# First attention: the causal constant of the maximum's diagonal blocks written by ScalarE instead of TensorE

**Profiler page.** How to read it: one execution, slowest core, us unless ns; L and a number is a source line. 1 busy time by engine, 2 the same in 40 slices (tenths; PEclk the granted TensorE clock), 3 DMA queues, 4 the chain that set the end, 5 groups by cost and what they waited for, 6 DMA issues and landing times. The chain is left out here.

```text
span 1928.7 us, 41802 instructions
## 1 busy us (share of the span) xinstructions
PE 1789.2 (93%) x11920; PEld 1328.8 (69%) x11920; DVE 1367.3 (71%) x3354; ACT 989.7 (51%) x1887; POOL 653.2 (34%) x825
## 2 busy tenths in 40 slices
PE   3999999999999999977999959999999999999997
PEld 2566665655665655546899947777777777777775
DVE  6888888888888888747734436666666666666665
ACT  1555555555555555535534425555555555555552
POOL 2222222222222222215766623333333333333311
PEclk9999999999999999979999979999999999999998
DMA  2561222122222122204623210000000000000000
GB/s 88 147 199 55 65 65 65 60 63 65 65 65 64 60 63 66 100 1 143 207 83 92 82 57 6 12 11 11 11 11 11 11 11 11 11 11 11 11 6 11
DMA packets 106335, 105.52 MB, mean 55 GB/s; under 512 B 13576, under 2 KB 76424, under 8 KB 106024
## 3 DMA queue, kind: packets, MB, share of 16 engines
q1 hardware_dynamic: 102184, 96.44, 16.7%
q0 software_dynamic: 4096, 8.40, 1.3%
HBM read 58.58 MB, written 46.14 MB: 54 GB/s over the span
## 5 line engine op out<-in xcount | busy, mean ns | idle before, releaser
L523 ACT ACTIVATE probs<-ps_b 128x512 f32<-128x512 f32 (+1 forms) x704 | 364.1, 561 | 347.0 <-PE ps_b L336 339.0
L639 DVE TENSOR_REDUCE neg_part<-ps_a 128x4 f32<-128x512 f32 x640 | 407.6, 684 | 29.4 <-PE ps_a L315 27.7
L778 POOL TENSOR_SCALAR_AFFINE_SELECT probs<-probs 128x512 f32<-128x512 f32 x256 | 163.8, 640 | 564.0 <-ACT probs L523 564.0
L315 PE MATMUL ps_a<-k_z,q_pk 128*128 128x512 f32 x640 | 314.1, 493 | 10.4 <-DVE neg_part L639 10.4
L336 PE MATMUL ps_b<-q_max,k_z 128*128 128x512 f32 (+3 forms) x1024 | 287.3, 336 | 6.4 <-ACT probs L523 5.8
L336 PEld LDWEIGHTS ps_b<-q_max,k_z 128*128 128x128 f32 x1024 | 182.7, 189 | 72.3 <-ACT probs L523 51.3
L352 PE MATMUL ps_o<-probs,v_pk 128*32 128x512 f32 (+3 forms) x2048 | 191.8, 447 | 0.0
L315 PEld LDWEIGHTS ps_a<-k_z,q_pk 128*128 128x128 f32 x640 | 123.0, 192 | 52.1 <-DVE neg_part L639 33.9
L1541 PE MATMUL ps<-xn,phi_k 128*128 128x130 f32 x1024 | 118.5, 276 | 0.0
L1541 PEld LDWEIGHTS ps<-xn,phi_k 128*128 128x128 f32 x1024 | 116.0, 191 | 0.1
L1398 POOL TENSOR_TENSOR qn_lo<-phi_q,qn_hi 128x512 fp32r<-128x512 f32 x64 | 93.8, 1476 | 61.6 <-ACT qn_hi L1641 60.4
(11 more groups left out here) (290 smaller groups left out, 3964.4 us busy)
## 6 DMA issues: line engine op xcount, KB each, us to landing
k_z<-k_scratch SPq DMA_DIRECT2D x256, 48.0 KB
q_pk<-q_scratch SPq DMA_DIRECT2D x256, 48.0 KB
k_scratch<-kq_hi SPq DMA_DIRECT2D x32, 256.0 KB, 2.9
q_scratch<-kq_hi SPq DMA_DIRECT2D x32, 256.0 KB, 3.1
x_sorted<-zeros SPq DMA_DIRECT2D x12, 512.0 KB, 4.7
x_in<-x_sorted SPq DMA_DIRECT2D x24, 256.0 KB, 2.8
y_sorted<-y_go SPq DMA_DIRECT2D x24, 256.0 KB, 2.4
k_scratch<-kq_lo SPq DMA_DIRECT2D x16, 256.0 KB, 2.9
```

Of the source, the lines that this page charges most:

```text
L315: pe.matmul(bank, q_pk[:, ga, s * P:(s + 1) * P], k_z[:, ga, :, kb * P:(kb + 1) * P], start=kb > s, stop=True, skip_group_check=True).then ...
L523: act.activation(probs[:, s % 2, h0:h0 + heads, 0:n], ps_b[score_bank(B_BANKS, UNITS, g, u)][:, 0:heads * n].rearrange("p (h c) -> p h c", ...
L639: dve.tensor_reduce(neg_part[:, ga % 2, s, :, kb], ps_a[score_bank(A_BANKS, BLOCKS, ga, k)][:].rearrange("p (h c) -> p h c", h=GH), AX.X, ...
L778: pool.affine_select(out=diag, in_=diag, compare_op=ALU.is_ge, fill=0.0, base=0, pattern=[[0, GH], [-1, P]], channel_multiplier=1).then_in ...
```

**Starting point.**

| | before |
|---|---|
| median of 3 executions | 1930.32 us (1928.18 to 1931.31) |
| the profiled execution's own time, and its span | 1930.41 us, 1928.7 us |
| TensorE (PE) busy | 1789.2 us, 93% |
| VectorE (DVE) busy | 1367.3 us, 71% |
| ScalarE (ACT) busy | 989.7 us, 51% |
| GpSimd (POOL) busy | 653.2 us, 34% |
| matmul of the constant, L313 | 256 of 387 ns |
| matmul of the maximum's scores, L315 | 640 of 493 ns |
| exponential, L523 | 704 of 561 ns |
| VectorE's reduction of a block, L639 | 640 of 684 ns |

**Reference program.**

```python
qkv = x @ w_qkv + b_qkv
q, k, v = jnp.split(qkv, 3, axis=-1)             # each to (B, 16, 512, 8)
scores = jnp.einsum('bhid,bhjd->bhij', q, k) * attn_scale
scores = jnp.where(j >= i, scores, -jnp.inf)
attn = jax.nn.softmax(scores, axis=-1)
out = jnp.einsum('bhij,bhjd->bhid', attn, v)
return out @ w_out + b_out
```

**Change tried.** The maximum's diagonal blocks no longer begin with a matmul of the constant. ScalarE copies the constant (float32, in SBUF, broadcast over the four heads) into the `ps_a` bank, after units 2, 5 and 7 for the diagonal blocks of rows 1, 2 and 3, and near the end of the step for row 0 of the next one. It waits for the reduction that frees the bank, and counts up `s_amask`; the block's matmul waits for that and accumulates onto what the bank holds, without a start flag. Before the first step TensorE writes each of the three banks once with start and stop flags. A semaphore of the setup is replaced to make room for the new one.

```diff
--- before.py
+++ after.py
@@ -57,6 +57,7 @@
 FIRST_BLOCK = [MAX_BLOCKS.index((s, s)) for s in range(NT)] + [BLOCKS]
 FIRST_UNIT = [next(u for u, t in enumerate(SCORE_TILES) if t[0] == s) for s in range(NT)] + [UNITS]
 PV_AFTER = (1, 3, 1, 0)
+MASK_AFTER = {2: 1, 5: 2, 7: 3}
 SPLIT_WEIGHTS = ("w_k0", "w_q0", "w_v0")
 LIMBS = 3
 LOW_LIMB = (1, 2)
@@ -192,7 +193,6 @@
         s_kq_out = sem("s_kq_out")
         s_set = sem("s_set")
         s_kz_zero = sem("s_kz_zero")
-        s_half_set = sem("s_half_set")
         s_bn, s_bn2 = sem("s_bn"), sem("s_bn2")
         s_veps1, s_rstd1, s_xn = sem("s_veps1"), sem("s_rstd1"), sem("s_xn")
         s_mx, s_xh, s_xl = sem("s_mx"), sem("s_xh"), sem("s_xl")
@@ -209,6 +209,7 @@
         s_veps2, s_rstd2, s_xn2 = sem("s_veps2"), sem("s_rstd2"), sem("s_xn2")
         s_n2ps, s_n2t, s_lgps, s_lg = sem("s_n2ps"), sem("s_n2t"), sem("s_lgps"), sem("s_lg")
         s_rank, s_run = sem("s_rank"), sem("s_run")
+        s_amask = sem("s_amask")
 
 
         STEP4 = GROUPS
@@ -309,9 +310,6 @@
 
                 s, kb = MAX_BLOCKS[k]
                 bank = ps_a[score_bank(A_BANKS, BLOCKS, ga, k)][:]
-                if kb == s:
-                    pe.matmul(bank, ident_b[:], mask_b[:].unsqueeze(1).broadcast_to([P, GH, P]),
-                              start=True, stop=False, skip_group_check=True)
                 pe.matmul(bank, q_pk[:, ga, s * P:(s + 1) * P], k_z[:, ga, :, kb * P:(kb + 1) * P],
                           start=kb > s, stop=True, skip_group_check=True).then_inc(s_a, 1)
 
@@ -325,7 +323,10 @@
                     if do_a and k < FIRST_BLOCK[s + 1]:
                         if k == 0:
                             wait(pe, s_kz[ga], ba, LOADS, LOADS, LOADS * NB)
-                        wait(pe, s_max, ba, BLOCK, read_before(A_BANKS, BLOCKS, ga, k), BLOCKS * STEPS)
+                        if k in FIRST_BLOCK:
+                            wait(pe, s_amask, ba, NT * STEP4, NT * ga + s + 1 + A_BANKS, NT * STEPS + A_BANKS)
+                        else:
+                            wait(pe, s_max, ba, BLOCK, read_before(A_BANKS, BLOCKS, ga, k), BLOCKS * STEPS)
                         block_score(ga, k)
                     if do_b:
                         if u == 0:
@@ -485,6 +486,9 @@
 
             pe.wait_ge(s_split, 11)
             pe.wait_ge(s_w, 16 * 9)
+            for bank in ps_a:
+                pe.matmul(bank[:], ident_b[:], mask_b[:].unsqueeze(1).broadcast_to([P, GH, P]),
+                          start=True, stop=True).then_inc(s_amask, 1)
             body(-2)
             pe.wait_ge(s_stage, 16 * (len(SPLIT_WEIGHTS) + GH))
             body(-1)
@@ -507,6 +511,14 @@
                     wait(act, s_proj, n, 2, i + 1, 2 * NB)
                     wait(act, s_kq_out, n, STORES, 0, STORES * NB)
                     act.activation(kq_hi[:, i, :], ps_m[i][:], ACT.Identity, bias=b_kq[:, i:i + 1]).then_inc(s_half, 1)
+
+            def mask_bank(b, g, s):
+
+                if exists(b):
+                    k = FIRST_BLOCK[s]
+                    wait(act, s_max, b, BLOCK, read_before(A_BANKS, BLOCKS, g, k), BLOCKS * STEPS)
+                    act.copy(ps_a[score_bank(A_BANKS, BLOCKS, g, k)][:].rearrange("p (h c) -> p h c", h=GH),
+                             mask[:].unsqueeze(1).broadcast_to([P, GH, P])).then_inc(s_amask, 1)
 
             def body(b):
                 for g in range(GROUPS):
@@ -523,6 +535,10 @@
                                 act.activation(probs[:, s % 2, h0:h0 + heads, 0:n],
                                                ps_b[score_bank(B_BANKS, UNITS, g, u)][:, 0:heads * n].rearrange("p (h c) -> p h c", h=heads),
                                                ACT.Exp, scale=HD0 ** -0.5).then_inc(s_exp, 1)
+                            if u in MASK_AFTER:
+                                mask_bank(*shifted(b, g, 2), MASK_AFTER[u])
+                            if u == (UNITS - 1 if g == 1 else UNITS - 2):
+                                mask_bank(*shifted(b, g, 3), 0)
                         bo, go = shifted(b, g, -1)
                         if s == 0 and exists(bo):
                             wait(act, s_pv, b, NT * STEP4, NT * g, NT * STEPS)
@@ -546,7 +562,7 @@
             act.wait_ge(s_split, 11)
             act.wait_ge(s_w, 16 * 9)
 
-            act.wait_ge(s_half_set, 1)
+            act.wait_ge(s_amask, A_BANKS)
             act.activation(rsum[:, 0:1], minus_half[:, 0:1], ACT.Exp).then_inc(s_tab, 1)
             body(-2)
             body(-1)
@@ -723,7 +739,7 @@
                                               pad[:, :, :, MAXROW_HI].bitcast(F32), ALU.subtract).then_inc(s_mcut, 1)
 
 
-            dve.memset(minus_half[:], -0.5).then_inc(s_half_set, 1)
+            dve.memset(minus_half[:], -0.5).then_inc(mem["own_dve"], 1)
             dve.memset(v_pk[:], 0.0).then_inc(s_set, 1)
             dve.memset(max_pad[:].bitcast(F32), 0.0).then_inc(s_set, 1)
             statistics(-2)
@@ -794,7 +810,6 @@
                             pool.tensor_tensor(rstd2[:, ds((b - 1) * NT, NT)], veps2[:], minus_half[:],
                                                ALU.pow).then_inc(s_rstd2, 1)
 
-            pool.wait_ge(s_half_set, 1)
             first_rstd(-2)
             for g in range(GROUPS):
                 for h in range(GH):
```

**Predicted.** TensorE's in-order queue was taken to set the pace, stalling on late exponentials. Per sequence 3 x 0.2 + 0.45 = 1.0 us, 16 us over 16 sequences, less 4 us for chains: 12 us, giving 1918 us, range 1890 to 1948.

**Effect.** New time over old: 1.0070, so slower.

| | before | after |
|---|---|---|
| median of 4 executions, same chip | 1929.25 us (1927.57 to 1931.31) | 1941.72 us (1940.59 to 1944.20) |
| the profiled execution's own time, and its span | 1930.41 us, 1928.7 us | 1944.2 us, 1942.5 us |

The kernel became slower: ratio 1.0070, 95% interval 1.0055 to 1.0086, some 13 us.

What follows compares the result with a forecast made beforehand.

Steps and rivals of the forecast that it cites:

- the step with the projections: One step in four of the first attention; more room on ScalarE, estimated to gain 0.45 us of the 0.96.
- the last two give back 0.48 us: Last two diagonal blocks of a step (rows 3 and 0): their constants leave TensorE, saving 0.48 us.
- an ordinary step: Three steps in four, without the projections: 0.3 us lost, 0.48 us given back, a gain of about 0.2 us each.
- allowance for such chains: Chains that now run VectorE, ScalarE, TensorE in the first attention: 4 us taken off the 16 us gain.
- The gain on TensorE: Constants removed at diagonal blocks: 256 at 0.24 us each, 0.96 us a step, 61 us over 64 steps.
- The burst of exponentials: ScalarE busy without pause, 413.80 to 417.16; copy after unit 2 delays units 6 and 7 0.55 us, net 0.3 lost.
- The other side: Copy behind late maxima holds back exponentials by VectorE's lag: 0.5 us lost a step, 32 us, 1962 us; slower 0.32.

**Why the prediction was wrong.**

The forecast was 12 us faster; the change made the kernel some 13 us slower (ratio 1.0070).

**The main cause** is the copy for row 2, which ScalarE makes between the exponentials of units 5 and 6. With that one constant put back on TensorE, and the other three still on ScalarE, the kernel took as long as before the change (ratio 0.9994, interval 0.9976 to 1.0011): this copy costs 0.76%, 14.7 us, more than the whole loss. It works in two ways, seen best in the step of group 0. The bank it writes comes free with the reduction of block 4, which VectorE makes late in the step in which it first takes the statistics of another sequence; ScalarE's queue stands still for 1.31 us there, with the exponentials of units 6 and 7 behind the copy. And the block of row 2, which used to follow the reduction directly, now follows reduction and copy, and waits 0.46 us. With this copy moved behind unit 7 (and row 3's behind unit 8) it no longer held those exponentials, and from the pair of units 6 and 7 to the last multiplication by v of the step it took 3.41 us: 3.88 with the copy behind unit 5, 3.00 with the constant on TensorE. So the two parts are 0.47 and 0.41 us a sequence. The step of group 2, with the other statistics, lost 0.34 us more (12.82 us from one `q_max` to the next, 12.48 with the constant on TensorE), and the later place took all of that away. The moved copies still left 1.0046 of the time before, for two reasons: the longer chain in group 0 stayed, and in the step with the projections row 2's block now waited 0.39 us for its copy, where before the move it had not waited. How long ScalarE stands still is no measure of the loss: with row 2's constant back on TensorE its other copies waited 84.9 us for VectorE, more than the 80.6 us of all four, and cost nothing.

**The step that failed** is the term "the last two give back 0.48 us" in the sum for an ordinary step: it put the copies for rows 2 and 3 at nothing. The forecast knew that a copy hurts where ScalarE works without a pause, and charged the copy behind unit 2 for that. But the stretch without a pause that it read from the trace ends with the exponentials of units 4 to 7 in one piece, so the copy behind unit 5 falls into it as well, and it was not charged. Nor did the sum ask when the reduction ends that this copy must wait for; its only allowance for such chains was 4 us in all, where this copy cost 14.7. Both could be seen in the trace of before: the diagonal block of row 2 itself waited for that reduction in the step with the statistics (0.16 us in front of the constant, 1.06 us in front of its weight load). A place where the consumer already waits for VectorE has no room for a copy of 0.6 us in between.

**The gain on TensorE was mis-sized.** It was priced at 0.24 us for each constant, 61 us in all before any loss. The kernel with no constants and no copies was only 17 us faster (ratio 0.9912, 0.9890 to 0.9934), so 0.07 us each. Two things took the rest. First, the distance from a block with its constant to the next matmul was compared with that of a matmul whose weights were already loaded. The scores' weight load ran under the constant's matmul; a block that has to wait for a reduction loads its weights only then, and is 0.34 us from the next unit, not 0.23 (302.89 to 303.23 in the kernel without constants; 312.43 to 312.77 at a block of the kernel before that has no constant either). Against 0.47 us with one, that saves 0.13. Second, TensorE then arrives early at blocks that wait for VectorE: without constants, blocks 3 to 5 began 0.60 us apart, each released by a reduction. TensorE's 193.50 us of 200 busy had been read as TensorE setting the pace throughout, but for the waits on exponentials. The Trainium skill, page "Perfetto Trace Analysis", opens with a warning that matmul busy time is a bad metric for how close a kernel is to roofline, because matmuls are pipelined. This case agrees in so far as 97% busy did not tell that leaving out 256 matmuls would win only 17 us.

**The burst of exponentials**, the stretch in which ScalarE works without a pause and into which the copy for row 1 falls, was named rightly as a cost, but put at 0.3 us a step net, 0.55 less 0.24. Putting the constant of row 1 back on TensorE as well as that of row 2 brought the ratio from 0.9994 to 0.9958, 7 us or 0.11 us a step; put back alone, with the copy of row 2 in place, it brought 0.13%, within the noise. That the rest hides behind VectorE, which holds the blocks of that part (0.60 us apart without any constant), fits the trace but no run shows it by itself. The copy's pitch had been put at 0.55 us from a row that reads 0.46 (414.77 to 415.23); from the start of the copy at 410.16 to the next exponential it was 0.52 us.

**The step with the projections** was expected to gain 0.45 us and gained 0.35 (13.32 to 12.97 us from the `q_max` before to its own). The 0.45 was an estimate without a sum, so the agreement in size is luck in part; its reason, more room on ScalarE at row 1's copy, is borne out: there TensorE's diagonal blocks waited for no copy. The three others were expected to gain 0.2 us each and lost 0.75, 0.13 and 0.13.

**The other side**, named as a rival in the forecast, is what happened in kind: the copy stands behind late maxima and holds back exponentials. Its price had been put at 0.5 us a step, 32 us; the net loss was about 0.2 us a step, since of the four steps of a sequence only the one with the first statistics pays in full (0.88 us) and the one with the second ones in part (0.34 us).

How the account closes, by the ratios, in this order: no constants at all 0.9912; the constants of rows 1 and 2 on TensorE with the copies of rows 0 and 3 on ScalarE 0.9958, 8 us better than before; the copy of row 1 in place of its constant adds 0.36%, and that of row 2 0.76% more, which gives 1.0070. One difference stays partly open: by ten sequences of the steady part the kernel with only row 2 back on TensorE is faster than before (49.73 against 50.28 us a sequence, 9 us in 16), and the timed runs show no difference. Over the whole attention its profiled execution is 4.6 us faster (773.1 against 777.7 us), which the interval of the ratio just allows (0.9976); its ten times scatter from 1920.20 to 1931.63 us.

**What to carry to other kernels.**

When work moves to an idle engine, look at what the moved instruction waits for and what stands behind it in that engine's queue: neither the engine's free time in total nor its time spent waiting tells the price. A copy put between a late producer and a consumer that already waits for it lengthens the path (here by 0.41 us for a copy of 0.6 us, net of the constant's matmul), and a later place in the queue does not mend that and can make another block wait that did not wait before. Before pricing a removal from a busy TensorE, leave the work out once: here 256 matmuls of 0.24 us were worth 17 us and not 61.

**What the runs showed of the hardware.**

A matmul of a constant in front of the scores is cheaper than it looks: 0.24 us by the distance to the next matmul (0.47 against 0.23), 0.13 us where the scores' weight load (0.19 us) would otherwise stand in the open behind a wait (0.47 against 0.34). ScalarE writes 128x512 float32 from SBUF into PSUM in 606 ns, the same as its 585 ns copy out of PSUM to within 4%. A copy of ScalarE that waits 1.31 us for VectorE keeps the exponentials behind it from starting, though their scores had been issued 2.16 us before they began.
